# Layer 1's first product in matmuls of 128 columns instead of 256

**Profiler page.** One profiled execution on the slowest core, in us unless ns is written; L12 is line 12 of the kernel. 1 busy time (PEld: TensorE's weight loads), 2 busy tenths in 40 slices (PEclk: granted clock), 3 DMA queues, 4 the chain that ended last, 5 costly groups with the idle time before them and its releaser, 6 DMA issues.

```text
span 1922.9 us, 45945 instructions
## 1 busy us (share of the span) xinstructions
PE 1877.3 (98%) x16843; PEld 1663.7 (87%) x16843; DVE 1307.5 (68%) x2706; ACT 783.1 (41%) x912; POOL 121.7 (6%) x206
## 2 busy tenths in 40 slices
PE   7589999999999999999999999999999999999999
PEld 4478888888888888888888888888888888888888
DVE  4999999999999999999983332122233555555553
ACT  0777767767777766776750100000001111111111
POOL 0001111111111111111110000000000000000000
PEclk9799999999999999999999999999999999999999
DMA  8589999999999999999985001400000211111111
GB/s 313 218 317 323 333 341 328 338 335 331 330 333 342 336 329 340 329 331 342 329 287 188 1 1 48 153 2 1 1 1 14 61 56 57 57 57 57 57 53 32
DMA packets 127272, 370.41 MB, mean 193 GB/s; under 512 B 12240, under 2 KB 65680, under 8 KB 94448
## 3 DMA queue, kind: packets, MB, share of 16 engines
q1 hardware_dynamic: 126928, 369.31, 54.6%
q0 software_dynamic: 160, 0.20, 0.1%
q10 hardware_dynamic: 128, 0.07, 0.0%
HBM read 327.49 MB, written 41.94 MB: 192 GB/s over the span
## 4 chain that ended last, share of the span: by engine, by line
PE 93%; DVE 1%; ACT 0%; DMA 0%; issue 0%; DVEq 0%; ACTq 0%; SPq 0%
PE bank L991 45%; PE bank L1041 23%; PE bank L1030 23%; PE bank L977 1%; ACT misc L419 0%; DMA aq_d<-misc 0%; DVE misc L626 0%; DVE misc L661 0%; DVE misc L644 0%; DVE misc L656 0%; DVE misc L649 0%; DVE misc L634 0%; DVE parts L676 0%; DVE x L916 0%; DVE misc L662 0%
## 5 line engine op out<-in xcount | busy, mean ns | idle before, releaser
L991 PE MATMUL bank<-z_region,misc 128*128 128x258 f16 x8192 | 915.4, 274 | 6.4 <-DVE misc L661 6.3
L991 PEld LDWEIGHTS bank<-z_region,misc 128*128 128x128 fp8e4 x8192 | 803.2, 98 | 107.8 <-issue 7.6
L419 ACT ACTIVATE misc<-stage_region 128x2048 uint8<-128x2048 f32 x252 | 474.1, 1905 | 109.5 <-DVE misc L649 85.4
L1041 PE MATMUL bank<-stage_region,f_region 128*128 128x256 f16 x4096 | 447.4, 273 | 0.0
L1030 PE MATMUL bank<-y_region,f_region 128*128 128x256 f16 x4096 | 447.3, 273 | 0.0
L1041 PEld LDWEIGHTS bank<-stage_region,f_region 128*128 128x128 fp8e4 x4096 | 400.7, 98 | 46.5
L1030 PEld LDWEIGHTS bank<-y_region,f_region 128*128 128x128 fp8e4 x4096 | 400.8, 98 | 46.4
L626 DVE TENSOR_SCALAR misc<-f_region,nf 128x4096 uint8<-128x4096 f32 x128 | 300.8, 2350 | 5.0 <-DMA f_region<-f_region 4.9
L661 DVE TENSOR_SCALAR misc<-misc 128x512 uint32<-128x512 uint32 x448 | 172.5, 421 | 19.2 <-issue 12.7
L544 ACT ACTIVATE sd<-mv,eps 128x1 f32<-128x1 f32 x64 | 18.8, 294 | 380.3 <-DVE mv L910 380.3
L527 ACT ACTIVATE misc<-bank 128x256 f32<-128x256 f32 x32 | 9.7, 390 | 386.5 <-PE bank L1030 386.5
(11 more groups left out here) (92 smaller groups left out, 907.5 us busy)
## 6 DMA issues: line engine op xcount, KB each, us to landing
stage_region<-in_adj SPq DMA_DIRECT2D x256, 1024.0 KB, 7.5
aq_d<-misc SPq DMA_DIRECT2D x64, 256.0 KB, 3.8
lt_d<-misc SPq DMA_DIRECT2D x64, 256.0 KB, 7.8
z_region<-aq_d SPq DMA_DIRECT2D x16, 1024.0 KB, 8.0
misc<-lt_d SPq DMA_DIRECT2D x64, 256.0 KB, 2.6
z_region<-in_in2T SPq DMA_DIRECT2D x8, 1024.0 KB, 15.9
y_region<-in_x SPq DMA_DIRECT2D x4, 1024.0 KB, 17.5
xt<-in_x SPq DMA_DIRECT2D x64, 64.0 KB, 3.2
```

The source lines that it names most:

```text
L419: act.activation(a[:, SLOT[k], :], stage[:, k, :], ACT.Copy, scale=float(3 << 2 * k)).then_inc(a_ready, 1)
L991: last = pe.matmul(acc(par, m), m_8[:, m, k % 2, i // HL, :, i % HL], z[:, t, m, 0:Z], start=(t == 0), stop=(t == T - 1))
L1041: last = pe.matmul(bank[4 + s][:, 0:2 * C], slab[:, r, t // HL, :, t % HL], z2[:, t, :], start=(t == 0), stop=(t == T - 1))
```

**Old kernel.**

| | before |
|---|---|
| time, median of 3 runs | 1924.38 us (1922.8 to 1924.43) |
| time of the profiled execution | 1924.66 us |
| its span | 1922.9 us |
| TensorE matmul busy | 1877.3 us (98%), 16843 instructions |
| TensorE weight load busy | 1663.7 us (87%), 16843 instructions |
| VectorE busy | 1307.5 us (68%) |
| ScalarE busy | 783.1 us (41%) |
| layer 1's first product (L1030) on the chain of waits | 23% of the span |
| mean granted TensorE clock | 0.992 of full speed |

**Reference program.**

```python
import jax, jax.numpy as jnp
def layer0(inlayer, inlayer2, adj_mat, W1, w2, b2, w3, b3):
    in_fts = jnp.einsum('ne,he->nh', inlayer2, W1)
    logits = (in_fts @ w2 + b2)[:, None] + (in_fts @ w3 + b3)[None, :]
    logits = adj_mat * logits
    bias_mat = -1000000000.0 * (1.0 - (adj_mat > 0).astype(jnp.float32))
    coefs = jax.nn.softmax(jax.nn.leaky_relu(logits, 0.01) + bias_mat, axis=1)
    return coefs @ inlayer

def layer1(x, mass, evals0, evals1, evecs, diffusion_time):      # V0, V1, C = 64, 128, 128
    x_spec = evecs.T @ (x * mass[:, None])                       # layer 1's first product
    e0 = jnp.exp(-evals0[:, None] * diffusion_time[0][None, :])
    e1 = jnp.exp(-evals1[:, None] * diffusion_time[1][None, :])
    coefs = (e0[:, None, :] * e1[None, :, :]).reshape(8192, 128)
    return evecs @ (coefs * x_spec)                              # its second product

x = layernorm(x + layer0(x, inlayer2, adj, W1, w2, b2, w3, b3))  # x 8192 x 128, adj 8192 x 8192
x = layernorm(x + layer1(x, mass, evals0, evals1, adj, diffusion_time))
```

**Patch.** Each product of layer 1's first product is issued as two matmuls: the first takes columns 0 to 127 of `y`, the second columns 128 to 255. Both have the same left side, and it is loaded for each. They write the two halves of the PSUM range that one matmul wrote. `start` is set for the first matmul into each bank, as before.

```diff
--- before.py
+++ after.py
@@ -1027,10 +1027,13 @@
                     for r in range(PI):
                         it = k * PI + r
                         for jt in range(BT):
-                            last = pe.matmul(bank[4 - 4 * par + jt // 2][:, (jt % 2) * 2 * C:(jt % 2 + 1) * 2 * C],
-                                             piece[:, k % RING, r, jt // HL, :, jt % HL], y[:, it, :],
-                                             start=(it == 0 and jt % 2 == 0), stop=(it == T - 1),
-                                             skip_group_check=True)
+                            for h in range(2):
+                                at = (jt % 2) * 2 * C + h * C
+                                last = pe.matmul(bank[4 - 4 * par + jt // 2][:, at:at + C],
+                                                 piece[:, k % RING, r, jt // HL, :, jt % HL],
+                                                 y[:, it, h * C:(h + 1) * C],
+                                                 start=(it == 0 and jt % 2 == 0 and h == 0), stop=(it == T - 1),
+                                                 skip_group_check=True)
                     last.then_inc(piece_used, 1)
 
             for g in range(G):
```

**After the run.** New time over old: 1.0053, so slower.

With the change the kernel took 1934.66 us (median of 4 runs, 1934.16 to 1935.37), against 1924.41 us before (4 runs in the same comparison): 10.25 us more, a ratio of 1.0053 with a 95% interval of 1.0039 to 1.0068. The profiled execution took 1934.65 us, its span is 1932.9 us.

The account below looks back on a forecast made before the run. TensorE was taken to bound layer 1's first product; 4096 added matmuls at 2.5 ns with hidden loads gave 1924.4 + 10 = about 1935 us. It predicted 1936 us, range 1926 to 2025 us.

Parts of the forecast that it names:

- That TensorE bounds this stretch: Layer 1's first product, 1024.14 to 1471.28 us: matmuls run without a gap, so anything added goes straight into the end.
- every wait of these two engines is for TensorE: Layer 1's first product: VectorE and ScalarE wait only for TensorE; VectorE needs 1.2 us a piece, TensorE about 7.
- That the 2.5 ns are paid per matmul: Layer 1's first product: each matmul costs about 2.5 ns beside its columns, so 4096 more give 10 us.
- the proportional reading: Layer 1's first product: the 2.5 ns scale with columns (2.3%), the load hides, time stays 1924.5 us; within 0.2%, chance 0.13.
- That the added loads hide: Layer 1's first product: 4096 added weight loads stay hidden behind matmuls, so 8192 x 55.8 = 457 us.
- 20.5: First stage: divisor in 2.00 / 20.5 = 98 ns, the claimed spacing of 128-column float32 products with their loads.
- the case of 64 ns a product: Layer 1's first product: if the load doesn't hide completely, 64 ns a product give 524 us, the kernel 2001.

**Why the prediction was right.**

**The main cause.** The kernel became slower by 10.25 us because every matmul of this kind (128x128 left side in 1 byte, with its own load, granted clock 1.00) costs 2.50 ns beside its columns, the change adds 4096 of them, and TensorE sets the end there without a gap: 4096 x 2.50 = 10.24 us, and the first product went from 447.15 to 457.39 us. It held in both directions: with half the matmuls, of 512 columns (half of the left sides left out, the columns streamed the same), the product took 442.03 us, 5.12 less, and 2048 x 2.50 = 5.12. The Trainium skill ("TensorE: Matmul & The Clock Gate", Wait — 56ns, not 53.3ns?) states a fixed cost of about 2.5 ns per matmul at the full array clock. The traces agree with it at 512, 256, 128 and 64 columns (215.83, 109.17, 55.83 and 29.20 ns from one matmul to the next).

**That TensorE bounds this stretch,** so that all that is added reaches the end. It held: the product's matmuls show no idle time in either trace, and the second product takes 447.20 us in both. VectorE and ScalarE only waited a little longer for TensorE. One reading beside it was too broad: that every wait of these two engines is for TensorE. In the kernel before, VectorE also waited 84.0 us for ScalarE, which had waited for TensorE before that; as TensorE was never idle, this changed nothing.

**That the 2.5 ns are paid per matmul, not in proportion to the columns.** The two spacings of the trace before (109.2 ns at 256 columns, 110.0 at 258) fitted both, and the prediction kept the proportional reading, by which nothing would have been lost, as the way to the other side, at a chance of 0.13. The spacing of 55.83 ns decides it, and the 512 columns decide it a second time without any added load.

**That the added loads hide,** though a load's record is 98 ns long and the next matmul of 128 columns comes after 56. It held, but the reasons given reached less far than the step. The first was that the records of float32 loads overlap elsewhere in the trace before, so a record's length is not the time for which the loader is held; this is so, but they start 110 ns apart there, not 56. The second was that float32 products of 128 columns come every 98 ns in the first stage, and that was misread: 20.5 stood for the count of all records that touch the 2 us, also those begun before. The starts of that line between 48 and 58 us, where the clock was 1.00:

```profile
L969 PE MATMUL bank<-y_region,ym x91: 275/275/275, 47.7 to 57.8; 128*128 128x128 f32 x91
```

That is 10.1 / 90 = 112 ns. None of the rows that the prediction used thus has loads closer than 109 ns; that they keep up at 56 was a guess with a chance attached, and the result and the runs, not the rows, bear it out. The changed kernel alone would not have shown how much room was left, as its load records fill the stretch (457.1 us busy, 0.0 idle). With four matmuls of 64 columns in place of one of 256, the loads came 29.2 ns apart without slowing the stream where it ran, about twice the rate of the changed kernel, though only every fourth load brought a new left side. With the halves' loop outside, so that no two neighbours had the same left side, the product took the same 457.39 us; it isn't that a repeated load is cheap. And split into 192 and 64 columns it took 457.39 us again, though the record of each new left side's load begins only with the short matmul, 27 ns before its own; so one short matmul is enough to cover a load.

**The sizes.** 457 us were forecast for the product and 457.39 came; 1936 us for the kernel, where 1934.66 came. The sum in the prediction itself gave 1935; no term stands for the last us. The upper end of the range, 2025 us, was wider than the outcome needed: it left room for the case of 64 ns a product (2001 us), a price that no row showed, and no run came near it at this number of matmuls.

**What stays open.** Each matmul here comes with one load, in every kernel that was run. The 2.5 ns are thus shown to be paid once per matmul with its load, independent of the columns and of whether the loader is idle in between; whether an added load without a matmul would cost them was not tried. Nor was a stream of 64-column matmuls that brings a new left side every time.

**What to carry to other kernels.**

On a saturated TensorE, what a matmul with a 1-byte left side of 128x128 costs is its columns at 2.4 GHz (the granted clock was 1.00) plus about 2.5 ns, and a split or a merge is priced by the count of matmuls alone: from 256 to 128 columns 2.3% of the stage was lost, from 256 to 512 columns 1.1% was won. This held from 512 down to 128 columns; at 64 the stream was also interrupted (below). The length of a load's record, or a loader that is "busy" all the time, is no sign that loads set the pace; look at the spacing of the matmuls against their columns. A trace in which two readings fit (per matmul or per column) is decided by a second width, not by more digits at the first. And the count of records in a short stretch takes in those that only touch it; a spacing is read from starts.

**What the runs showed of the hardware that was not expected.**

**Gaps of issue in a long unrolled stream of short matmuls.** With 64 columns TensorE stopped 13 times, mostly for 1 to 3 us, about 25 us in all, waiting for nothing that the profile shows, and often after 128 matmuls or a multiple of that. The queue that brings instructions, of the kernel with 128 columns and then of the kernel with 64 columns (packets, MB, share):

```profile
q8 instruction: 78, 1.28, 0.3%
```

```profile
q8 instruction: 142, 2.33, 0.5%
```

Before there were 46 packets. Each step of 4096 or 8192 matmuls, which with their loads are 8192 or 16384 instructions, adds 32 or 64 packets: 256 instructions, or 128 matmuls with loads, to a packet. At 29.2 ns a packet is used up in 3.7 us, at 55.8 ns in 7.1. Busy time by stretches of the kernel with 64 columns (PE, PEld, DVE, ACT, POOL, granted clock, DMA share, GB/s):

```profile
1024.00:1052.00 28.00, 18.23 (x606) 17.81 (x605) 5.06 (x13) 1.93 (x6) 1.37 (x4) 1.00 0.95 307
...
1080.00:1190.00 110.00, 110.00 (x3778) 110.00 (x3775) 30.30 (x31) 9.94 (x15) 0.00 (x0) 1.00 0.02 4
1198.00:1266.00 68.00, 55.41 (x1815) 54.73 (x1812) 14.54 (x15) 4.27 (x7) 0.00 (x0) 0.97 0.40 129
```

Nearly all of the gap time lies where the DMA engines load data (share 0.95 and 0.40), and none of it in the 110 us where they carry little else (0.02); three gaps of 0.1 to 0.3 us stand outside. The kernel after, with 128 columns, in the first of these stretches:

```profile
1024.00:1052.00 28.00, 28.00 (x506) 28.00 (x503) 6.28 (x14) 1.87 (x6) 1.19 (x4) 1.00 0.95 307
```

It had the same traffic and no gap. This fits instructions that arrive late behind data when TensorE uses them up every 3.7 us. It is argued from where the gaps stand and how far apart they are; no run took the data traffic away to show it, and the kernel ran once.

**Half the clock, and no 2.5 ns.** In the same kernel the granted clock fell to 0.50 (1.2 GHz) at 1209.4 us, right behind stops of 1.15 and 2.04 us, and was back at 1.00 by 1213 us; the stops of 1.8 to 2.9 us between 1030 and 1053 us had left it at 1.00. At 0.50 the 63 matmuls of 64 columns came 53.3 ns apart, which is 64 columns at 1.2 GHz with nothing beside them, where at 1.00 it was 29.2, with 2.5. So the 2.5 ns are not paid at every clock. It cost 1.5 us here, and the records of the loads were 130 ns long in it.

**How short a spacing the loads allow.** In a stream in which each matmul has its own load, the matmuls came 215.83 ns apart at 512 columns, 55.83 at 128 and 29.20 at 64, each time the columns at 2.4 GHz plus 2.5 ns, while a load's record was 98 ns long at each spacing. In the unbroken stream it begins about 2 ns after the matmul before its own, at every width: 107 ns ahead of its own matmul at 256 columns, 54 at 128, and 27 where the matmul before has 64. A matmul thus begins on time up to 71 ns before the end of its load's record. The Trainium skill ("TensorE: Matmul & The Clock Gate", Back-to-back issue gap) gives such streams about 81 ns at 128 columns and about 131 ns at 512; here the measurement differs from both and decides.
